# A bias as three bfloat16 rows, earlier running sums in linear attention, and a logits product moved into the stage before it

## The chip, the cores and the metric

The kernel runs on one core of a Trainium2 chip. The metric is the device time of one execution in microseconds (us); the kernel before took 1679.05 us, the median of 3 runs (1679.04 to 1679.32). PE is TensorE, PEld its weight loads, DVE is VectorE, ACT ScalarE, POOL GpSimd, SP SyncE.

## The reference

Two transformer layers with adaptive layer norm work on x of 4 x 1024 tokens and 128 columns. Layer 0 is linear attention and then a mixture of 8 experts; layer 1 is an attention with predicted future keys and then a mixture of 64 experts whose weights are Kronecker products, once up (32x32 to 64x64) and once down. What the change touches, cut to its core:

```python
# layer 0, linear attention: 16 heads, 4 features for Q and K, 8 columns of V for each
Q = phi(x @ wq + bq); K = phi(x @ wk + bk); V = x @ wv + bv      # phi(x) = elu(x) + 1
kv  = cumsum(einsum('bhtf,bhtg->bhtfg', K, V), axis=time)
Z   = 1 / (einsum('bhtf,bhtf->bht', Q, cumsum(K, axis=time)) + 1e-6)
out = einsum('bhtf,bhtfg->bhtg', Q, kv) * Z
x   = x + gate * (out @ wo + bo)
# layer 1, Kronecker experts, used for up and then, on gelu(up), for down
logits = x_flat @ W_router.T;  vals, idx = top_k(logits, 2);  probs = softmax(vals)
Y = einsum('nkoi,nij,nkpj->nkop', A[idx], x, B[idx]);  out = einsum('nkop,nk->nop', Y, probs)*scale + bias
```

## The kernel before

The program is a row of stages, and a barrier of all engines stands between two of them: `setup`, `linear_attention`, `experts`, four stages of layer 1's attention and its experts' input, then `route` (up), `kronecker_up`, `down_logits`, `route` (down), `kronecker_down`. Within a stage each engine runs its own list of instructions in the order in which the code is written, and semaphores tie the lists together.

`setup` (L98) loads the condition vectors and their matrices `WMOD` and x on SP's queue, the projections on ACT's queue, and the query, key and value biases into row 0 of `BQKV`, which DVE has cleared. From L162 on a chain of ACT, DVE and PE makes the shifts, scales and gates.

`linear_attention` (L283) takes 8 chunks of 128 tokens of all 4 batches. Most steps run by halves of two batches (`HALF_BATCHES`). For chunk i, PE turns the normalised x (L251), multiplies it by `WQKV` (L510) and adds the bias by a second product of a matrix of ones with `BQKV` (L511), which is zero but for row 0; all operands are float32. DVE makes the features `PHI` and the products of keys and values `KVP` (`features`, L348 and L301). PE makes the running sums within the chunk on top of the sums so far (L523 to L526, `cum_mm`). DVE multiplies them by the queries (`products`, L363, L365), reduces and divides (`outputs`, L374 to L387). PE adds the later part to the sums so far (L535), turns the output (L251 on `O`), and multiplies it by `WO` (L546); DVE adds `bo` (`projected`, L397), and POOL gates it and adds it to x (L450, L453). DVE also makes the layer norm's statistics of chunk i+2 (`stats`, L322, L329) and applies those of chunk i+1 (`apply`, L338), for which POOL raises the variance to the power -0.5 (`rstd`, L432, L437). The order by chunk on DVE is: products of half 0, apply (i+1), products of half 1, outputs, features (i+1), projected of half 0, stats (i+2), projected of half 1. On PE: sums of chunk i, then turn and QKV of chunk i+1, the later part of i, the turned output and the projection of i.

`kronecker_up` (L2142) ends with `product(q)` for 8 blocks of 32 pairs (L2183); DVE scales and adds the bias (L2241), ACT applies gelu (L2260), and POOL copies each block in another layout into `HL` (L2216). Meanwhile SP loads the down router's weights `WD` and the down tables A and B. `down_logits` (L2478), a stage of its own, multiplies `WD` by `HL` in 128 products of 256 columns (L2499), while ACT, DVE and POOL split the two tables into two bfloat16 parts each (`Split`, L1978); at its end ACT copies the logits to `LT` (L2508).

Of the kernel before, what the change touches and what calls it, by code (L numbers as in the profile page):

```python
# [23 lines left out]
P = 128  # L24
# [73 lines left out]
def setup(nc, m, c, dram):  # L98

    loaded, cond_loaded, bias_set = m.sem("loaded"), m.sem("cond_loaded"), m.sem("bias_set")  # L100
# [3 lines left out]
    bias = [(c.BQKV[0:1, 0:64], dram["L0_attn_bq"].rearrange("(o n) -> o n", o=1)),  # L104
            (c.BQKV[0:1, 64:128], dram["L0_attn_bk"].rearrange("(o n) -> o n", o=1)),
            (c.BQKV[0:1, 128:256], dram["L0_attn_bv"].rearrange("(o n) -> o n", o=1))]
# [12 lines left out]
    with nc.Block() as block:  # L119

        @block.sync
        def _(sp):
            for dst, src in cond:
                sp.dma_start(dst, src).then_inc(cond_loaded, 16)
            sp.dma_start(c.X[:, :, :], dram["L0_attn_x"].rearrange("b (n p) d -> p (b n) d", p=P)
                         ).then_inc(loaded, 16)
            sp.wait_ge(bias_set, 1)
            for dst, src in bias:
                sp.dma_start(dst, src).then_inc(loaded, 16)
            sp.wait_ge(loaded, 16 * (len(loads) + 1 + len(bias)))  # L130
# [27 lines left out]
        def _(act):  # L158
            for dst, src in loads:
                act.dma_start(dst, src).then_inc(loaded, 16)  # L160
# [13 lines left out]
        def _(dve):  # L174
            nc.vector.memset(c.BQKV[:, :], 0.0).then_inc(bias_set, 1)
# [107 lines left out]
def linear_attention(nc, m, c, dram):  # L283
# [20 lines left out]
    with nc.Block() as block:  # L304
# [10 lines left out]
        def _(dve):  # L315
# [108 lines left out]
        def _(pool):  # L424
# [17 lines left out]
            for i in range(NC):  # L442
                for h, half, _ in HALF_BATCHES:
# [3 lines left out]
                                            ).then_inc(s["k_sum"], 1)  # L447
                for h, half, _ in HALF_BATCHES:
# [6 lines left out]
                    if h == 0 and i + 2 < NC:  # L455
                        rstd(i + 2)
# [37 lines left out]
        def _(pe):  # L494
# [8 lines left out]
            def qkv(i):  # L503
                for h, half, batches in HALF_BATCHES:
# [7 lines left out]
                    last.then_inc(s["qkv_mm"], 1)  # L512

            turn(0)
            qkv(0)
            for i in range(NC):
                more = i + 1 < NC
                for h, half, batches in HALF_BATCHES:
                    pe.wait_ge(s["phi"], nth(i, h))
                    pe.wait_ge(s["k_sum"], 2 * i + h if i else 1)  # L520
                    pe.wait_ge(s["kv_dve"], nth(i, h))
                    kp = c.PS[:, h, 0:128]
                    nc.tensor.matmul(kp, c.UPTO[:, :], c.PHI[:, half, 64:128], start=True, stop=False)  # L523
                    nc.tensor.matmul(kp, c.ONES[:, :], c.KSUM[:, half, :], start=False, stop=True)
                    for b in batches:
                        last = nc.tensor.matmul(c.PS[:, 4 + b, :], c.UPTO[:, :], c.KVP[:, i % 2, b, :],  # L526
                                                start=(i == 0), stop=True, skip_group_check=True)
                    last.then_inc(s["cum_mm"], 1)
# [9 lines left out]
                for h, half, batches in HALF_BATCHES:  # L538
# [3 lines left out]
                    turn_half(nc, c, 2 + h, 256, c.O, batches).then_inc(s["o_turned"], 1)  # L542
                for h, half, batches in HALF_BATCHES:
# [1304 lines left out]
E1 = 64  # L1848
# [293 lines left out]
def kronecker_up(nc, m, c, dram):  # L2142

    names = ("w_mm", "w_out", "gath_mm", "gath_dve", "gath_act", "one_mm", "t_out", "two_mm", "y_out", "x_laid",
             "gelu_out")
    s = {n: m.sem("ku_" + n) for n in names}
    HOT = c.OHT[:, :, :].rearrange("p k (s r n) -> p k s r n", s=NSB, r=2)

# [42 lines left out]

    with nc.Block() as block:
# [16 lines left out]
        def _(pool):  # L2209
# [4 lines left out]
            for q in range(NQ):  # L2214
                pool.wait_ge(s["gelu_out"], q + 1)
                nc.gpsimd.tensor_copy(c.HL[:, q, :, :], c.HD[:, q * GROUP:(q + 1) * GROUP, :].rearrange("p n o -> p o n"))  # L2216

        @block.vector
        def _(dve):
# [18 lines left out]
            for q in range(NQ):  # L2238
# [3 lines left out]
                                               ALU.mult, ALU.add).then_inc(s["y_out"], 1)  # L2242

        @block.scalar
        def _(act):
# [11 lines left out]
            for q in range(NQ):  # L2257
                act.wait_ge(s["y_out"], q + 1)
                h = c.HD[:, q * GROUP:(q + 1) * GROUP, :]
                nc.scalar.activation(h, h, ACT.Gelu).then_inc(s["gelu_out"], 1)  # L2260

        @block.tensor
        def _(pe):
# [214 lines left out]
def down_logits(nc, m, c):  # L2478

    mm = m.sem("dl_mm")  # L2480
    split = Split(nc, m, c, "dl", rows_down(c), c.down_loaded, 8)
    with nc.Block() as block:

        @block.gpsimd
        def _(pool):
            split.subtract_second(pool)

        @block.vector
        def _(dve):
            split.subtract_first(dve)  # L2490

        @block.tensor
        def _(pe):
            pe.wait_ge(c.wd_loaded, 16 * 2 * NQ)
            for o in range(64):
                y = 64 * (o % 2)
                for r in range(2):
                    z = 64 * r
                    last = nc.tensor.matmul(c.PS[y:y + 64, 1 + r, 0:PAIRS].rearrange("p (q n) -> p q n", q=NQ),  # L2499
                                            c.WD[z:z + 64, o, :], c.HL[z:z + 64, :, o, :],  # L2500
                                            start=(o < 2), stop=(o >= 62))
            last.then_inc(mm, 1)

        @block.scalar
        def _(act):
            split.round_off(act)
# [190 lines left out]
```

## Time and profile before

| | |
|---|---|
| time, median of 3 runs | 1679.05 us |
| time of the profiled execution | 1673.22 us |
| its span, first to last instruction | 1671.5 us |
| mean granted TensorE clock | 0.932 |
| PE busy | 1448.9 us (87%) |
| DVE busy | 1121.1 us (67%) |
| ACT busy | 702.0 us (42%) |
| POOL busy | 414.5 us (25%) |

The span is what the trace covers. The profiled execution took 1.72 us more than its span, and 5.83 us less than the median of the timed runs. The shares are means over stages that differ: `linear_attention` lies from 17.9 to about 156 us, `kronecker_up` and `down_logits` end at about 1535 and 1554 us.

### The profile page before, as it was taken

What the parts mean: (1) busy time and instruction counts of PE and PEld (TensorE: products, weight loads), DVE (VectorE), ACT (ScalarE), POOL (GpSimd) and SP (SyncE); (2) the same over time, 40 slices, a digit from 0 to 9 for tenths busy, and PEclk for the clock granted to TensorE, in tenths of its full rate; (3) what the DMA queues carried; (4) which work ended last, traced back from release to release, by engine and by line L of the source; (5) the groups of instructions that cost most, each with busy time, mean ns of one, the idle gap of its engine ahead of it and who ended that gap; (6) DMA issues with size and microseconds to landing.
All of it is one profiled execution on the core that took longest, in us unless ns stands there. A gap on an engine that the chain in (4) does not pass through costs nothing. (4 is left out here: it accounts for less than half of the span.)

```text
span 1671.5 us, 36037 instructions
## 1 busy us (share of the span) xinstructions
PE 1448.9 (87%) x13060; PEld 883.3 (53%) x13060; DVE 1121.1 (67%) x2654; ACT 702.0 (42%) x949; POOL 414.5 (25%) x717
## 2 busy tenths in 40 slices
PE   6895999999999788499999989999967864697797
PEld 4553666666666444134434334434327762696697
DVE  5996555555556698687868768778637755464467
ACT  2211233333223255436656556566644423425214
POOL 1332000000000254413222222322323441608302
PEclk9997999999999899679999999999989986898799
DMA  5000000000000154411201211120012226221203
GB/s 169 1 1 1 0 1 0 0 0 0 0 0 0 47 169 150 98 31 26 35 22 21 37 26 21 22 39 2 3 57 95 95 66 163 56 55 41 52 4 54
DMA packets 91543, 69.35 MB, mean 41 GB/s; under 512 B 49781, under 2 KB 72054, under 8 KB 91126
## 3 DMA queue, kind: packets, MB, share of 16 engines
q1 hardware_dynamic: 90662, 66.94, 16.1%
q8 instruction: 101, 1.65, 0.4%
q14 instruction: 60, 0.49, 0.1%
q10 hardware_dynamic: 720, 0.26, 0.1%
HBM read 43.66 MB, written 23.13 MB: 40 GB/s over the span
## 5 line engine op out<-in xcount | busy, mean ns | idle before, releaser
L1267 DVE TENSOR_REDUCE MP<-PS 128x1 f32<-128x512 f32 (+3 forms) x768 | 382.9, 551 | 103.5 <-PE PS L1408 64.4
L1384 ACT ACTIVATE PT<-PS 128x1024 f32<-128x1024 f32 (+3 forms) x384 | 290.1, 811 | 161.2 <-PE PS L1454 160.5
L1404 PE MATMUL PS<-KS,QS 96*128 96x512 bf16 (+3 forms) x768 | 240.1, 346 | 28.4 <-DMA KS<-qk_parts 21.3
L1454 PE MATMUL PS<-QS,KS 99*128 99x512 bf16 (+3 forms) x768 | 189.7, 331 | 14.6 <-issue 7.8
L1352 POOL TENSOR_SCALAR_AFFINE_SELECT PT<-PT 128x256 f32<-128x256 f32 x256 | 102.0, 407 | 369.0 <-ACT PT L1384 367.3
L716 ACT ACTIVATE SG<-PS 128x1024 f32<-128x1024 f32 x72 | 73.7, 1023 | 259.6 <-PE PS L759 259.5
L1404 PEld LDWEIGHTS PS<-KS,QS 96*128 96x128 bf16 x768 | 71.1, 98 | 203.6 <-DVE MP L1267 112.4
L664 DVE TENSOR_TENSOR HH<-PS,SG 128x1024 f32<-128x1024 f32 x72 | 88.1, 1224 | 132.8 <-PE PS L765 132.7
L1431 PE MATMUL PS<-PT,VG 128*32 128x512 f32 (+3 forms) x1536 | 163.7, 498 | 5.9 <-POOL PT L1352 5.5
L748 PEld LDWEIGHTS PS<-WD,HH 128*128 128x128 f32 x1152 | 138.7, 192 | 30.6 <-issue 30.6
L748 PE MATMUL PS<-WD,HH 128*128 128x128 f32 x1152 | 138.9, 275 | 0.0
L759 PE MATMUL PS<-HT,WG 128*128 128x512 f32 x288 | 137.9, 602 | 0.0
L765 PE MATMUL PS<-HT,WU 128*128 128x512 f32 x288 | 136.4, 596 | 0.0
L1408 PE MATMUL PS<-LATER,IDENTB 128*128 128x128 bf16 x512 | 113.1, 229 | 0.0
L1454 PEld LDWEIGHTS PS<-QS,KS 99*128 99x128 bf16 x768 | 63.7, 99 | 65.6 <-ACT PT L1384 26.0
L656 DVE SCALAR_TENSOR_TENSOR Y<-PS,CW,Y 128x128 f32<-128x128 f32 x256 | 72.1, 344 | 32.5 <-PE PS L748 32.5
L765 PEld LDWEIGHTS PS<-HT,WU 128*128 128x128 f32 x288 | 54.4, 191 | 71.3 <-issue 65.8
L233 POOL TENSOR_TENSOR VE<-MV,EPS 128x2 f32<-128x2 f32 x16 | 3.1, 195 | 314.1 <-DVE MV L225 314.1
L759 PEld LDWEIGHTS PS<-HT,WG 128*128 128x128 f32 x288 | 50.4, 193 | 38.8 <-issue 38.8
L2183 PE MATMUL PS<-TB,HD 64*64 64x64 f32 x2048 | 61.0, 218 | 2.7 <-ACT TB L2250 1.2
L2183 PEld LDWEIGHTS PS<-TB,HD 64*64 64x64 f32 x2048 | 60.4, 135 | 3.6 <-DVE TB L2224 2.9
L1431 PEld LDWEIGHTS PS<-PT,VG 128*32 128x32 f32 x1536 | 30.5, 108 | 56.6 <-issue 33.2
(308 smaller groups left out, 2403.6 us busy)
## 6 DMA issues: line engine op xcount, KB each, us to landing
future_v<-VF SPq DMA_DIRECT2D x8, 1024.0 KB, 4.3
VF<-future_v SPq DMA_DIRECT2D x8, 1024.0 KB, 6.4
qk_parts<-PARTS SPq DMA_DIRECT2D x24, 256.0 KB, 2.6
QS<-qk_parts SPq DMA_DIRECT2D x96, 64.0 KB
KS<-qk_parts SPq DMA_DIRECT2D x96, 64.0 KB
XR<-ht_mid SPq DMA_DIRECT2D x8, 512.0 KB, 18.4
h<-H SPq DMA_DIRECT2D x8, 256.0 KB, 2.3
H<-h SPq DMA_DIRECT2D x8, 256.0 KB, 2.9
```

The source lines that it names most:

```text
L664: nc.vector.tensor_tensor(c.HH[:, e % 2, :, :], c.PS[:, 4:6, :], c.SG[:, e % 2, :, :], ALU.mult).then_inc(mul_done, 1)
L748: last = nc.tensor.matmul(c.PS[:, OUT_BANK[e], b * P:(b + 1) * P], c.HH[:, e % 2, k, b * P:(b + 1) * P], c.WD[:, e, k, :], start=(k == 0), ...
L759: last = nc.tensor.matmul(c.PS[:, 2 * (e % 2) + k, :], c.WG[:, e, k * P:(k + 1) * P], HT, start=True, stop=True)
L765: last = nc.tensor.matmul(c.PS[:, 4 + k, :], c.WU[:, e, k * P:(k + 1) * P], HT, start=True, stop=True)
L1267: nc.vector.reduce_max(c.MP[:, t, half, h:h + 1], c.PS[:, max_bank(u), 0:w], X_AXIS).then_inc(max_taken, 1)
L1352: nc.gpsimd.affine_select(out=diagonal, in_=diagonal, compare_op=ALU.is_ge, fill=0.0, base=0, pattern=[[0, 2], [1, P]], channel_multiplier ...
L1384: nc.scalar.activation(c.PT[:, u % 2, p, :, 0:w], c.PS[:, 2 * p:2 * p + 2, 0:w], ACT.Exp).then_inc(exp_done, 1)
L1404: last = nc.tensor.matmul(c.PS[:, bank, 0:w], c.QS[0:KM, slot, h, t * P:(t + 1) * P], c.KS[0:KM, slot, h, 512 * half:512 * half + w], star ...
L1408: last = nc.tensor.matmul(c.PS[:, bank, w - P:w], c.IDENTB[:, :], c.LATER[:, :], start=False, stop=True)
L1431: last = nc.tensor.matmul(c.PS[32 * h:32 * h + 32, 6, o:o + w], c.VG[:, g % 2, s, h, :], c.PT[:, u % 2, h // 2, h % 2, 0:w], start=(s == 0 ...
L1454: mm = nc.tensor.matmul(c.PS[:, h, 0:w], c.KS[0:KA, g, h, s * P:(s + 1) * P], c.QS[0:KA, g, h, first:first + w], start=True, stop=True)
L2183: last = nc.tensor.matmul(c.PS[z:z + 64, 4 * (q % 2) + bank, slot * 64:slot * 64 + 64], c.HD[z:z + 64, n, :], c.TB[z:z + 64, n, :], start= ...
```

## The change

Three parts.

1. The bias. `BQKV` now gets the biases in all 128 rows, by three loads at the head of ACT's queue instead of the end of SP's. DVE splits them into bfloat16 parts in `BPART`: rows 0, 32 and 64 hold the rounded bias, the rounded rest, and the rounded rest of that. `BONES` is bfloat16 and has ones in rows 0, 32 and 64 only. The bias product is then one in bfloat16, `BONES` by `BPART`.
2. The order in `linear_attention`. PE makes the running sums of half 0 of chunk i+1 ahead of the output projection of chunk i; DVE does stats, then the products of that half, then both `projected`. POOL raises both powers of chunk i+2 ahead of the two gatings of chunk i.
3. The stage `down_logits` is gone. Its products stand at the end of PE's list in `kronecker_up`, in two halves of 128 columns each; the first needs four of the eight copied blocks, the second all. The split of the tables stands at the end of ACT's and DVE's lists; the second subtraction is DVE's instead of POOL's, and the copy of the logits goes before the last cast.

```diff
 def setup
-    bias = [(c.BQKV[0:1, 0:64], dram["L0_attn_bq"].rearrange("(o n) -> o n", o=1)),
+    bias = [(c.BQKV[:, 0:64], dram["L0_attn_bq"].partition_broadcast(P)),
...
         def _(sp):
-            sp.wait_ge(bias_set, 1)
-            for dst, src in bias:
-                sp.dma_start(dst, src).then_inc(loaded, 16)
...
         def _(act):
+            for dst, src in bias:
+                act.dma_start(dst, src).then_inc(bias_loaded, 16)
             for dst, src in loads:
                 act.dma_start(dst, src).then_inc(loaded, 16)
...
         def _(dve):
-            nc.vector.memset(c.BQKV[:, :], 0.0).then_inc(bias_set, 1)
+            dve.wait_ge(bias_loaded, 16 * 3)
+            nc.vector.tensor_copy(c.BPART[:, :], c.BQKV[:, :]).then_inc(bias_parts, 1)
+            dve.wait_ge(bias_parts, 1)
+            for o, n in ((32, 32), (64, 64)):
+                nc.vector.tensor_tensor(c.BQKV[o:o + n, :], c.BQKV[o:o + n, :], c.BPART[o:o + n, :], ALU.subtract
+                                        ).then_inc(bias_parts, 1)
...
+            nc.vector.memset(c.BONES[:, :], 0.0).then_inc(bias_parts, 1)
+            dve.wait_ge(bias_parts, 6)
+            for o in range(0, 96, 32):
+                nc.vector.memset(c.BONES[o:o + 1, :], 1.0)
             dve.wait_ge(silu_done, 1)
 def linear_attention, DVE
+            products(0, 0)
             for i in range(NC):
                 more = i + 1 < NC
-                products(i, 0)
                 if more:
                     apply(i + 1)
                 products(i, 1)
...
-                projected(i, 0)
                 if i + 2 < NC:
                     stats(i + 2)
+                if more:
+                    products(i + 1, 0)
+                projected(i, 0)
                 projected(i, 1)
 POOL
+                if i + 2 < NC:
+                    rstd(i + 2)
                 for h, half, _ in HALF_BATCHES:
                     pool.wait_ge(s["y"], nth(i, h))
...
-                    if h == 0 and i + 2 < NC:
-                        rstd(i + 2)
 PE
-                        last = nc.tensor.matmul(o, c.ONES[:, :], c.BQKV[:, :], start=False, stop=True)
+                        last = nc.tensor.matmul(o, c.BONES[:, :], c.BPART[:, :], start=False, stop=True)
...
+            sums(0, 0)
             for i in range(NC):
                 more = i + 1 < NC
-                for h, half, batches in HALF_BATCHES:
...
+                sums(i, 1)
...
+                if more:
+                    sums(i + 1, 0)
                 for h, half, batches in HALF_BATCHES:
                     pe.wait_ge(s["o_out"], nth(i, h))
 def kronecker_up
+    def logits(sb, blocks):
+        for o in range(64):
+            y = 64 * (o % 2)
+            for r in range(2):
+                z = 64 * r
+                last = nc.tensor.matmul(
+                    c.PS[y:y + 64, 1 + r, sb * SB:(sb + 1) * SB].rearrange("p (q n) -> p q n", n=GROUP),
+                    c.WD[z:z + 64, o, :], c.HL[z:z + 64, blocks, o, :], start=(o < 2), stop=(o >= 62))
+        return last
 DVE
+            split.subtract_first(dve)
+            for n, (rows, two, low) in enumerate(split.tables):
+                dve.wait_ge(split.low, n + 1)
+                nc.vector.tensor_tensor(low[0:E1, :], rows[0:E1, :], low[0:E1, :], ALU.subtract)
 ACT
+            act.wait_ge(c.down_loaded, 16 * 8)
...
+            nc.scalar.copy(two[E1:P, :], rows[E1:P, :])
+            act.wait_ge(s["logit_mm"], NSB)
+            nc.scalar.copy(c.LT[:, :].rearrange("p (r n) -> p r n", r=2), c.PS[:, 1:3, 0:PAIRS])
+            rows, two, low = split.tables[1]
+            nc.scalar.copy(two[E1:P, :], rows[E1:P, :])
 PE
+            pe.wait_ge(c.wd_loaded, 16 * 2 * NQ)
+            pe.wait_ge(s["y_out"], NQ - 1)
+            for sb in range(NSB):
+                blocks = slice(sb * NQ // NSB, (sb + 1) * NQ // NSB)
+                pe.wait_ge(s["laid"], (sb + 1) * NQ // NSB)
+                logits(sb, blocks).then_inc(s["logit_mm"], 1)
-def down_logits(nc, m, c):
...
-            m.stage(down_logits, c)
```

On PE, in `linear_attention`, the end of one chunk and the start of the next before the change (KVP by LOWER is the later part, IDENT and O the turned output, WO and OT the projection, the rows with UPTO and ONES the running sums):

```order
L535 MATMUL PS<-KVP,LOWER 128x512 x4
L251 MATMUL PS<-IDENT,O 128x128 x4
L546 MATMUL PS<-WO,OT 128x128 x4
L523 MATMUL PS<-PHI,UPTO 128x128
L524 MATMUL PS<-KSUM,ONES 128x128
L526 MATMUL PS<-KVP,UPTO 128x512 x2
L523 MATMUL PS<-PHI,UPTO 128x128
```

and after it, the same place:

```order
L555 MATMUL PS<-KVP,LOWER 128x512 x4
L265 MATMUL PS<-IDENT,O 128x128 x4
L536 MATMUL PS<-PHI,UPTO 128x128
L537 MATMUL PS<-KSUM,ONES 128x128
L539 MATMUL PS<-KVP,UPTO 128x512 x2
L568 MATMUL PS<-WO,OT 128x128 x4
L536 MATMUL PS<-PHI,UPTO 128x128
```

The sums of half 0 of the next chunk have passed the projection; those of half 1 stay behind it. On DVE, from the features of the next chunk (PHI, KVP) on, before the change:

```order
L348 SCALAR_TENSOR_TENSOR PHI<-NEG,POSV 128x256
L301 TENSOR_TENSOR KVP<-PHI,PS 128x512 x2
L397 TENSOR_TENSOR Y<-PS,BO 128x256
L322 BN_STATS ST<-X 128x6 x4
L329 BN_AGGR MV<-ST 128x2 x4
L397 TENSOR_TENSOR Y<-PS,BO 128x256
L363 TENSOR_TENSOR PROD<-PS,PHI 128x512 x2
L365 TENSOR_TENSOR KPROD<-PS,PHI 128x128
L338 TENSOR_SCALAR XN<-X,MV,RSTD 128x128 x4
```

and after it:

```order
L362 SCALAR_TENSOR_TENSOR PHI<-NEG,POSV 128x256
L315 TENSOR_TENSOR KVP<-PHI,PS 128x512 x2
L336 BN_STATS ST<-X 128x6 x4
L343 BN_AGGR MV<-ST 128x2 x4
L377 TENSOR_TENSOR PROD<-PS,PHI 128x512 x2
L379 TENSOR_TENSOR KPROD<-PS,PHI 128x128
L411 TENSOR_TENSOR Y<-PS,BO 128x256 x2
L352 TENSOR_SCALAR XN<-X,MV,RSTD 128x128 x4
```

Both `projected` (Y) now stand behind the products PROD and KPROD. On ACT, at the end of `kronecker_up`, after the change (the casts stood behind a barrier before, with the copy to LT last):

```order
L2300 ACTIVATE HD<-HD 128x2048 x8
L2303 CAST TWO<-XR 128x2048 x2
L2306 CAST LOW<-XR 64x2048 x2
L2308 CAST TWO<-XR 64x2048
L2310 COPY LT<-PS 128x512
L2312 CAST TWO<-XR 64x2048
```

One cast is now behind the copy of the logits.

## Rows read from the trace of the kernel before

**Rows 1.** Windows: stretch, us, busy us (and instructions) by engine, clock, DMA, GB/s.

```profile
92.10:107.57 15.47, 13.96 (x58) 8.61 (x57) 14.35 (x37) 3.47 (x10) 5.51 (x11) 1.00 0.01 1
```

**Rows 2.** Timeline of DVE in that chunk: start us, us, instruction, idle before it.

```profile
92.10 1.29 DVE L363 TENSOR_TENSOR PROD<-PS,PHI 128x512 f32<-128x512 f32 x2 [0.82 <-PE PS L526]
...
93.50 2.14 DVE L338 TENSOR_SCALAR XN<-X,MV,RSTD 128x128 f32<-128x128 f32 x4
...
103.58 1.28 DVE L301 TENSOR_TENSOR KVP<-PHI,PS 128x512 f32<-128x512 f32 x2
104.95 0.43 DVE L397 TENSOR_TENSOR Y<-PS,BO 128x256 f32<-128x256 f32 x1
105.30 0.86 DVE L322 BATCH_NORM_STATS2 ST<-X 128x6 f32<-128x128 f32 x4
...
106.36 0.39 DVE L397 TENSOR_TENSOR Y<-PS,BO 128x256 f32<-128x256 f32 x1
```

**Rows 3.** Timeline of PE in the following chunk.

```profile
110.50 0.44 PE L251 MATMUL PS<-IDENT,XN 128*128 128x128 f32 x2 [0.81 <-DVE XN L338]
...
112.37 0.59 PE L511 MATMUL PS<-BQKV,ONES 128*128 128x256 f32 x2
...
115.40 3.60 PE L535 MATMUL PS<-KVP,LOWER 128*128 128x512 f32 x8
...
119.67 1.16 PE L546 MATMUL PS<-WO,OT 128*128 128x128 f32 x8 [0.24 <-ACT OT L491]
```

**Rows 4.** Timeline of the first chunk, several engines.

```profile
23.28 1.06 PE L511 MATMUL PS<-BQKV,ONES 128*128 128x256 f32 x2
26.09 0.38 ACT L478 ACTIVATE NEG<-PS 128x256 f32<-128x256 f32 x1 [1.62 <-PE PS L511]
27.24 1.29 DVE L301 TENSOR_TENSOR KVP<-PHI,PS 128x512 f32<-128x512 f32 x2
28.67 0.46 PE L523 MATMUL PS<-PHI,UPTO 128*128 128x128 f32 x2 [0.73 <-DVE KVP L301]
31.11 1.29 DVE L363 TENSOR_TENSOR PROD<-PS,PHI 128x512 f32<-128x512 f32 x2 [0.70 <-PE PS L526]
```

**Rows 5.** Timeline of DVE, the last chunk's products.

```profile
138.50 1.29 DVE L363 TENSOR_TENSOR PROD<-PS,PHI 128x512 f32<-128x512 f32 x2 [1.74 <-PE PS L526]
140.66 1.29 DVE L363 TENSOR_TENSOR PROD<-PS,PHI 128x512 f32<-128x512 f32 x2 [0.68 <-PE PS L526]
```

**Rows 6.** Setup: timeline of ACT, and ACT's DMA queue from 0 to 22 us.

```profile
6.62 0.21 ACT L162 ACTIVATE COND<-COND 128x8 f32<-128x8 f32 x1 [2.13 <-DMA WMOD<-in_L_wmod]
...
q10 hardware_dynamic: 720, 0.26, 4.9%
```

**Rows 7.** Timeline, end of `kronecker_up` to the down `route`, several engines.

```profile
1506.35 21.00 PE L2183 MATMUL PS<-TB,HD 64*64 64x64 f32 x691 [0.22 <-issue]
1528.00 7.36 POOL L2216 COPY TB<-HD 128x2048 f32<-128x2048 f32 x2 [0.20 <-ACT HD L2260]
1529.77 1.91 ACT L2260 ACTIVATE HD<-HD 128x2048 f32<-128x2048 f32 x1 [1.83 <-DVE HD L2241]
1536.16 16.78 PE L2499 MATMUL PS<-TB,XR 64*64 64x256 f32 x256 [8.82 <-PEq L72]
1553.01 0.59 ACT L2508 COPY LT<-PS 128x512 f32<-128x512 f32 x1 [4.97 <-PE PS L2499]
1554.31 1.08 PE L2125 MATMUL PS<-II,LT 128*128 128x64 f32 x8 [1.36 <-PEq L72]
```

**Rows 8.** Groups by line, 1495 to 1555 us: count | busy us, mean ns | idle.

```profile
L1999 DVE TENSOR_TENSOR XR<-XR,TWO 128x2048 f32<-128x2048 f32 x2 | 4.5, 2289 | 8.3 <-ACT TWO L1990 8.3
L1993 ACT CAST LOW<-XR 64x2048 bf16<-64x2048 f32 x2 | 3.8, 1899 | 0.6 <-DVE XR L1999 0.6
```

**Rows 9.** Windows, columns as in rows 1.

```profile
1343.00:1351.00 8.00, 6.15 (x44) 5.63 (x44) 2.54 (x6) 2.90 (x5) 3.55 (x5) 1.00 0.01 3
...
1536.00:1537.00 1.00, 0.84 (x8) 0.61 (x12) 0.00 (x0) 0.86 (x1) 0.00 (x0) 0.50 0.00 0
```

More of the change, by code:

```diff
@@ L98, in setup @@
 def setup(nc, m, c, dram):
-    loaded, cond_loaded, bias_set = m.sem("loaded"), m.sem("cond_loaded"), m.sem("bias_set")
+    loaded, cond_loaded = m.sem("loaded"), m.sem("cond_loaded")
+    bias_loaded, bias_parts = m.sem("bias_loaded"), m.sem("bias_parts")
     silu_done, bc_done, masks = m.sem("silu_done"), m.sem("bc_done"), m.sem("masks")
@@ L126, in _ @@
                          ).then_inc(loaded, 16)
-            sp.wait_ge(bias_set, 1)
-            for dst, src in bias:
-                sp.dma_start(dst, src).then_inc(loaded, 16)
-            sp.wait_ge(loaded, 16 * (len(loads) + 1 + len(bias)))
+            sp.wait_ge(loaded, 16 * (len(loads) + 1))
         @block.gpsimd
@@ L174, in _ @@
         def _(dve):
-            nc.vector.memset(c.BQKV[:, :], 0.0).then_inc(bias_set, 1)
+            dve.wait_ge(bias_loaded, 16 * 3)
[4 more added lines that the diff above has]
+                                        ).then_inc(bias_parts, 1)
+            dve.wait_ge(bias_parts, 3)
+            for o, n in ((32, 32), (64, 64)):
+                nc.vector.tensor_copy(c.BPART[o:o + n, :], c.BQKV[o:o + n, :]).then_inc(bias_parts, 1)
+            dve.wait_ge(bias_parts, 5)
+            nc.vector.tensor_tensor(c.BPART[64:128, :], c.BQKV[64:128, :], c.BPART[64:128, :], ALU.subtract)
+            nc.vector.memset(c.BONES[:, :], 0.0).then_inc(bias_parts, 1)
+            dve.wait_ge(bias_parts, 6)
+            for o in range(0, 96, 32):
+                nc.vector.memset(c.BONES[o:o + 1, :], 1.0)
             dve.wait_ge(silu_done, 1)
@@ L510, in qkv, with sums @@
                         nc.tensor.matmul(o, c.HT[:, b, :], c.WQKV[:, :], start=True, stop=False)
-                        last = nc.tensor.matmul(o, c.ONES[:, :], c.BQKV[:, :], start=False, stop=True)
+                        last = nc.tensor.matmul(o, c.BONES[:, :], c.BPART[:, :], start=False, stop=True)
                     last.then_inc(s["qkv_mm"], 1)
+            def sums(i, h):
+                half, batches = HALF_BATCHES[h][1:]
+                pe.wait_ge(s["phi"], nth(i, h))
+                pe.wait_ge(s["k_sum"], 2 * i + h if i else 1)
+                pe.wait_ge(s["kv_dve"], nth(i, h))
+                kp = c.PS[:, h, 0:128]
+                nc.tensor.matmul(kp, c.UPTO[:, :], c.PHI[:, half, 64:128], start=True, stop=False)
+                nc.tensor.matmul(kp, c.ONES[:, :], c.KSUM[:, half, :], start=False, stop=True)
+                for b in batches:
+                    last = nc.tensor.matmul(c.PS[:, 4 + b, :], c.UPTO[:, :], c.KVP[:, i % 2, b, :],
+                                            start=(i == 0), stop=True, skip_group_check=True)
+                last.then_inc(s["cum_mm"], 1)
             turn(0)
             qkv(0)
+            sums(0, 0)
             for i in range(NC):
                 more = i + 1 < NC
-                for h, half, batches in HALF_BATCHES:
[L519 to L528, printed above, removed]
+                sums(i, 1)
                 if more:
@@ L2144, in kronecker_up @@
     names = ("w_mm", "w_out", "gath_mm", "gath_dve", "gath_act", "one_mm", "t_out", "two_mm", "y_out", "x_laid",
-             "gelu_out")
+             "gelu_out", "laid", "logit_mm")
     s = {n: m.sem("ku_" + n) for n in names}
     HOT = c.OHT[:, :, :].rearrange("p k (s r n) -> p k s r n", s=NSB, r=2)
+    split = Split(nc, m, c, "ku", rows_down(c), c.down_loaded, 8)
     def gather(table, n):
@@ L2260, in _ @@
                 nc.scalar.activation(h, h, ACT.Gelu).then_inc(s["gelu_out"], 1)
+            act.wait_ge(c.down_loaded, 16 * 8)
+            for rows, two, low in split.tables:
+                nc.scalar.copy(two, rows).then_inc(split.first, 1)
+            for n, (rows, two, low) in enumerate(split.tables):
+                act.wait_ge(split.rest, n + 1)
+                nc.scalar.copy(low[0:E1, :], rows[0:E1, :]).then_inc(split.low, 1)
+            rows, two, low = split.tables[0]
+            nc.scalar.copy(two[E1:P, :], rows[E1:P, :])
[3 more added lines that the diff above has]
+            nc.scalar.copy(two[E1:P, :], rows[E1:P, :])
         @block.tensor
@@ L2475, in _ @@
                 product(q, c.TB, c.HD).then_inc(s["two_mm"], 1)
-def down_logits(nc, m, c):
[L2480 to L2506, printed above, removed]
-            act.wait_ge(mm, 1)
-            nc.scalar.copy(c.LT[:, :].rearrange("p (r n) -> p r n", r=2), c.PS[:, 1:3, 0:PAIRS])
 class Tiles:
```

8 lines of the change are left out of this document (5 added, 3 removed).

## The prediction, made before the changed kernel ran

> **What bounds the kernel now.** I read the page's table by engine first: no engine bounds the whole span, so each touched stage has to be read by itself. Then windows cut at DVE's first product of a chunk, then the timelines of DVE and PE in the same chunk, then the end of `kronecker_up`.
>
> In linear attention one chunk takes 15.47 us, PE is busy 13.96 and DVE 14.35 of it, at the full clock of 2.4 GHz [rows 1]. Neither is saturated: they hand the work round. DVE waits 0.82 us for PE's running sums before its first product, and is a little held up again before it adds `bo` [rows 2]; PE waits 0.81 us for the normalised x and 0.24 for the copied output [rows 3]. So the chunk is a loop through both engines, and what ends DVE's wait is PE's place in line: the sums of half 0 stand behind the projection.
>
> At the other place PE ends its products at 1527.35, POOL its last two layout copies at 1535.36, a barrier follows, and the logits run from 1536.16 to 1552.94. The copy to `LT` at 1553.01 ends the stage and the down `route` starts PE at 1554.31 [rows 7]. PE has been idle for 8.82 us there and starts at 1.2 GHz [rows 9].
>
> **Linear attention, order.** With the new order DVE has, between the end of the features of half 0 and the products, the features of half 1 and the stats. In start-to-start times (records of DVE overlap by 0.08: 0.43 long at 104.95, the next at 105.30) that is 0.45 + 1.20 for the features (a PHI, and KVP's 1.28 less 0.08), and 1.06 for the stats (105.30 to 106.36) [rows 2], in all 2.71 us. What PE needs from the end of KVP to DVE's first product is 2.67 us: KVP starts at 27.24 and is through at 28.44, PE starts at 28.67, DVE at 31.11 [rows 4]. The two nearly agree, and PE is free in time: it waits for KVP, having done the turned output about 1 us before. So DVE's wait disappears, and DVE becomes the bound of the chunk. It is then late on nothing: the projection is done 1.0 us after the sums and wanted after 1.4 us of products; the powers, two of about 0.95 us each, begin with the stats and are wanted 2.1 to 3.2 us later.
>
> What goes for each of the six middle chunks is 15.47 - (106.36 + 0.34 - 92.10) = 0.87 us ahead of the products, and 104.95 - 103.58 - 1.20 = 0.17 ahead of `projected` [rows 1, 2]: 1.04 x 6 = 6.2 us. The last chunk has no stats to cover the wait. Before, it took 1.74 + 0.68 us of waits there [rows 5] and 0.18 ahead of `projected`, 2.6 in all. Now it waits 2.67 - 1.65 = 1.0 for half 0, and for half 1 until PE has done the projection (1.0) and the second sums (2.2), less the 2.1 that DVE has to do: 1.1. It gains 0.5 to 0.7; I take 0.6. DVE's apply stays at 2.14 us, since POOL's gatings run beside it before and after. Bounds of the order: 2.5 us if half of each wait stays (PE's sums late by 0.4 us per chunk), 9 us if apply also runs partly alone.
>
> **The bias product.** In float32 it costs PE 0.43 us at full clock: 7 products from 112.37 to 115.40 [rows 3]. In bfloat16 I take a quarter, 0.11; the rows do not show a 128-wide one here, so the bounds are nothing saved and 0.43 saved. Four per chunk take 1.3 us off PE. That is worth nothing more in the steady chunk, where DVE is now the bound; it is what lets PE be early. In the first chunk it is on the path: PE is at 1.2 GHz, so a float32 product takes twice 0.43, 0.86 (the record has 1.06, with its tail) [rows 4], and the exp of half 0 waits for two of them and starts at 26.09. Both become 0.65 shorter, and the first sums follow: 2 x 0.65 = 1.3 us. Bounds: 0 (the clock rises so much later as the products are earlier) and 1.7.
>
> **Setup.** The three broadcast loads are 384 packets ahead of the others. ACT's queue has 720 packets that take 4.9% of 16 engines over 22 us, 24 ns each [rows 6]: 384 x 24 / 16 = 0.6 us of all engines while the condition matrices load, which is what ACT waits for at 6.62. The rest of the stage hangs on that. I take 0.5 us of loss, bounds 0 and 1.0. DVE's split of the bias, some 3 us of small instructions, lies under this wait, and PE wants DVE's broadcasts only 2.5 us after it. The stage no longer waits for the bias at the end of SP's queue, but that was not last.
>
> **The logits.** PE goes on at 1527.4 at full clock, four blocks being copied. The 691 records of products of 64 columns took 21.00 us, 0.0304 each and 0.061 for a product of two [rows 7]; two quadrants worked at a time there, four do in the logits, so 128 columns need no longer: 128 x 0.060 = 7.7 us a half, and 6.85 if only the columns count. The first half ends at 1535.1, the second starts at POOL's last copy, 1535.4, and ends at 1543.1. ACT starts its casts at 1531.7 behind gelu [rows 7]: two first parts and two low parts of 1.90 each, the first pair to 1535.5, the second behind DVE's subtractions of 2.29 [rows 8] (to 1540), one second cast (to 1541.9), the logits' copy 0.6 (to 1543.8), and the last cast to 1545.7. DVE is done by 1542.7. With the barrier as before (1554.31 less 1553.60) `route` starts at 1546.4 instead of 1554.3: 7.9 us. It starts 3.3 us after PE's last product instead of 1.4, perhaps at the low clock; that is 0.4 us on its four products (1.08 us now at full clock) [rows 7]. Net 7.5 us. Bounds: 5.5 and 9.
>
> POOL's copies and DVE's subtractions of two SBUF tensors now overlap for 1.8 us, in which the row of apply (2.14 us for four with POOL at work) is the nearest sign of a slowdown. The Trainium skill, VectorE: DVE Perf Modes, section Two Vector instructions with no wait between them, has the second SBUF read interface shared with GpSimd; by it the sum would lose up to about 1 us here, and no row shows such a subtraction beside POOL.
>
> **The sum.** 6.2 + 0.6 + 1.3 - 0.5 + 7.5 = 15.1 us. Against the profiled execution of 1673.22 us (span 1671.5) that is 1658.1, against the median of the timed runs, 5.8 us higher, 1679.05 - 15.1 = 1664.0. A change of under 0.2%, 3.4 us, could not be told from none.
>
> **The rivals.**
>
> (a) The handover stays. PE's sums come late after all, because the qkv products of the next chunk are held by `products` of half 1 or the later-part products reach past DVE's KVP. For it: the margin is only 2.71 against 2.67 us. Against it: PE's list is 1.3 us shorter. The order then gives 2.5 instead of 6.8: 4.3 us less, 1668.3.
>
> (b) Halving the logits doubles their number, and if a product of 128 columns costs as much as one of 256 (16.78 us for 128 of them, a third of that at the low clock; some 14 us without it) each half takes 14 us. The logits end at 1556.4 and the stage 1.9 + 0.7 + 0.6 later, 1559.6: a loss of 5.3 where 7.5 was gained. 1664.0 + 12.8 = 1676.8. Against it: 64-column products took 0.061 us with two quadrants.
>
> (c) The other side: TensorE's clock falls in linear attention. PE's busy time falls from 13.96 to 12.7 us of a chunk of 14.4, with one gap of about 1 us. At 1.2 GHz a chunk needs 25 us of PE, 11 us more. From the second such chunk on the change is lost; with two it gives 1664.0 + 22 = 1686. Against it: a stretch of 8 us with PE busy for only 6.15 kept the full clock [rows 9], and the clock was still full in the gaps of 0.8 us. The Trainium skill, TensorE: Matmul & The Clock Gate, section A second HAM failure mode: psum-queue depth-cycling, says that frequent small idle times between groups of matmuls can make the clock swing; by it this case has a chance of its own, and this trace, with gaps in each chunk at a clock of 1.00, speaks against it here.
>
> (d) Better than the sum: the logits at 6.85 a half, apply partly alone, no loss in setup: 4 us more, 1660.
>
> **How the numbers follow.** Forecast 0.68; (a) 0.14; (b) 0.04; (c) 0.03; (d) 0.11. The range takes in (d) and most of (a), 1659 to 1669.5. Faster by over 0.2% are the forecast, (a) and (d), 0.93; within 0.2% is (b), 0.04; slower is (c), 0.03.
>
> **What would show it.** Right: DVE busy without a wait on PE between chunks and about 14.4 us from one first product to the next; the first exp near 25 us; PE's logits in two groups of 7 to 8 us, the second behind POOL's last copy; PE's first product of the down route about 15 us earlier in the span. Wrong: a wait of DVE on the sums of half 0 in each chunk (a), logits of over 20 us (b), a granted clock under 0.9 between 45 and 130 us (c), or ACT's silu in setup later than 7.6 us. The prediction as a whole is wrong if experts or attention, which are not touched, move by more than 1 us.

## The result, and the profile after

| | before | after |
|---|---|---|
| time, median | 1679.32 us (5 runs, 1679.04 to 1679.75) | 1670.93 us (5 runs, 1668.67 to 1675.04) |
| ratio, 95% interval | | 0.9953 (0.9936 to 0.9969) |
| profiled execution, its span | 1673.22, 1671.5 us | 1670.93, 1669.2 us |
| DVE busy | 1121.1 us | 1134.0 us |
| mean granted clock | 0.932 | 0.928 |

The change gained 8.4 us where 15.1 were forecast; 1670.9 lies above the range's end of 1669.5. Timed again beside other runs (10 executions) it took 1671.43 us against 1677.48, a ratio of 0.9968 (0.9951 to 0.9984): 5.4 to 8.4 us is what can be said. In these later comparisons single executions of the kernel before lay between 1673.3 and 1685.8 us, so a few us are told better by stage than by the whole.

Times of the stages in one profiled execution each, from the first instruction of a stage to that of the next (us). "End of up" runs from the end of the last gelu to the first instruction of the down route, and is part of "up and logits". "Untouched" is from `experts` to the up route's end.

```
                        setup  linear att.  untouched  up and logits  (end of up)  down route
before                  17.04    144.24      1270.3       121.87        22.59        13.03
after                   20.34    140.48      1275.7       113.73        15.66        13.90
after, timed again      19.49    140.96      1272.6       116.36        15.44        13.90
bias alone              19.25    139.33      1272.3       119.51        21.57        13.04
order alone             17.57    142.19      1272.9       119.98        21.27        13.03
logits alone            17.41    144.24      1271.1       116.55        15.66        13.90
```

Between before and after the touched stages gained -3.3 + 3.8 + 8.1 - 0.9 = 7.7 us. The untouched ones took 5.3 us more, close to the 5.8 us by which the profiled execution of the kernel before lay under its timed runs. "Up and logits" is 121.87, 119.51 and 119.98 us in three traces with its old code, so the trace that the prediction used was the longest of them. Against the other two the stage gained about 6 us and not 8.1.

A middle chunk of linear attention after the change, as windows (columns as in [rows 1]):

```profile
106.41:121.62 15.21, 12.57 (x55) 7.13 (x54) 15.00 (x38) 3.58 (x10) 5.46 (x10) 1.00 0.01 2
45.00:130.00 85.00, 70.19 (x296) 40.12 (x295) 83.91 (x204) 20.61 (x58) 32.72 (x60) 1.00 0.00 1
```

It takes 15.21 us instead of 15.47 [rows 1], though DVE is busy for 15.00 of them and waits for nobody: the new order did what it was to do. The clock is full, so rival (c) is out. The timeline of the same chunk, DVE, POOL and PE:

```profile
106.41 1.25 DVE L377 TENSOR_TENSOR PROD<-PS,PHI 128x512 f32<-128x512 f32 x2
106.71 0.71 POOL L453 TENSOR_TENSOR RSTD<-VE,HALF 128x2 f32<-128x2 f32 x1
107.66 0.70 POOL L453 TENSOR_TENSOR RSTD<-VE,HALF 128x2 f32<-128x2 f32 x1
107.78 0.75 DVE L411 TENSOR_TENSOR Y<-PS,BO 128x256 f32<-128x256 f32 x2
108.33 0.72 POOL L468 TENSOR_TENSOR Y<-Y,MROW 128x256 f32<-128x256 f32 x1
108.44 2.98 DVE L352 TENSOR_SCALAR XN<-X,MV,RSTD 128x128 f32<-128x128 f32 x4
109.13 0.72 POOL L471 TENSOR_TENSOR X<-X,Y 128x256 f32<-128x256 f32 x1
109.81 0.72 POOL L468 TENSOR_TENSOR Y<-Y,MROW 128x256 f32<-128x256 f32 x1
110.61 0.72 POOL L471 TENSOR_TENSOR X<-X,Y 128x256 f32<-128x256 f32 x1
111.34 1.27 DVE L377 TENSOR_TENSOR PROD<-PS,PHI 128x512 f32<-128x512 f32 x2
111.47 0.44 PE L265 MATMUL PS<-IDENT,XN 128*128 128x128 f32 x2 [1.05 <-DVE XN L352]
```

The 0.82 us wait of [rows 2] is gone, but `apply`, the four subtractions of L352, now takes 2.98 us instead of 2.14. All four of POOL's gatings stand beside it. They begin at 108.33, as soon as the first `projected` is done, because the powers are out of their way. The last subtraction ends at 111.42, 0.09 us after the last gating (110.61 + 0.72). The second and the fourth subtraction by themselves:

```profile
109.06 0.88 DVE L352 TENSOR_SCALAR XN<-X,MV,RSTD 128x128 f32<-128x128 f32 x1
110.54 0.88 DVE L352 TENSOR_SCALAR XN<-X,MV,RSTD 128x128 f32<-128x128 f32 x1
```

Both start 0.07 us before a gating (109.13, 110.61), and both still end 0.09 us behind it. All four subtractions end in this way, each behind a gating of its own.

Setup: timeline of ACT and PE, then a window, ACT's queue and a load of SP's with its time to landing:

```profile
8.59 0.21 ACT L162 ACTIVATE COND<-COND 128x8 f32<-128x8 f32 x1 [1.89 <-DMA WMOD<-in_L_wmod]
14.98 1.49 PE L219 MATMUL PS<-WMOD,CB 128*128 128x384 f32 x2
...
4.00:5.00 1.00, 0.00 (x0) 0.00 (x0) 0.00 (x0) 0.00 (x0) 0.00 (x0) 1.00 0.28 72
...
q10 hardware_dynamic: 1152, 0.39, 7.5%
WMOD<-in_L_wmod SPq DMA_DIRECT2D x2, 384.0 KB, 5.9
```

The silu starts 1.97 us later than in [rows 6]. `WMOD` lands 5.9 us after its issue, 4.0 before. The DMA engines are not full meanwhile: a share of 0.28 between 4 and 5 us, where it was 1.03 before. What the three broadcast loads cost is not the time of their packets. Another 1.3 us went to PE. Its first pairs of products in L219 took 1.49 and 1.11 us, where a later pair takes 0.81 and the kernel before had 0.81 from the first pair on. The granted clock reads 1.00 there in both traces, so the rows do not say what slowed them.

The first and last chunk:

```profile
27.86 0.38 ACT L494 ACTIVATE NEG<-PS 128x256 f32<-128x256 f32 x1
...
136.78 1.29 DVE L377 TENSOR_TENSOR PROD<-PS,PHI 128x512 f32<-128x512 f32 x2 [0.93 <-PE PS L539]
139.84 1.29 DVE L377 TENSOR_TENSOR PROD<-PS,PHI 128x512 f32<-128x512 f32 x2 [0.91 <-PE PS L539]
```

The exp starts 6.65 us into the stage, where [rows 4] had 26.09 - 17.90 = 8.19; the waits of the last chunk are 1.8 us instead of 2.4 [rows 5]. The end of `kronecker_up`, POOL, ACT, DVE and PE:

```profile
1535.25 3.68 ACT L2303 CAST TWO<-XR 128x2048 bf16<-128x2048 f32 x2
1535.75 3.78 POOL L2251 COPY TB<-HD 128x2048 f32<-128x2048 f32 x1
1537.16 4.52 DVE L2021 TENSOR_TENSOR XR<-XR,TWO 128x2048 f32<-128x2048 f32 x1 [3.77 <-ACT TWO L2303]
1539.59 7.22 PE L2222 MATMUL PS<-TB,XR 64*64 64x128 f32 x256 [1.59 <-POOL TB L2251]
1541.71 1.90 ACT L2306 CAST LOW<-XR 64x2048 bf16<-64x2048 f32 x1 [2.78 <-DVE XR L2021]
1548.35 1.89 ACT L2312 CAST TWO<-XR 64x2048 bf16<-64x2048 f32 x1
1551.04 1.94 PE L2147 MATMUL PS<-II,LT 128*128 128x64 f32 x8 [4.23 <-PEq L72]
```

A half of the logits takes 7.22 us. The first subtraction takes 4.52 us where [rows 8] had 2.29, and ends 2.15 us after POOL's copy. The route's product takes 1.94 us at the low clock.

### The profile page after: what moved, and what is told of

The parts are those of the page before. It is cut to its first block and busy times, and to the rows that moved or that the text cites. A ratio compares the mean times of both kernels' runs of the same rounds, so it can differ in the third digit from the quotient of the medians.

```text
span 1669.2 us, 36471 instructions
## 1 busy us (share of the span) xinstructions
PE 1444.4 (87%) x13284; PEld 878.2 (53%) x13284; DVE 1134.0 (68%) x2665; ACT 703.2 (42%) x949; POOL 406.2 (24%) x715
```

## The experiments

Twelve kernels ran, each compared with the kernel before on the same chip (medians 1678.3, 1678.0 and 1677.5 us). My theory after the result: DVE's subtractions cannot run beside a POOL instruction that reads tensors; and the bias loads at the head of ACT's queue hold up the other loads, those of SP's queue too. The rival: the order leaves a bound on PE or POOL, and setup is late for having more to load.

**The parts alone.** The first kernel is the one before with part 1 only.

> The kernel before with the bias part alone. By the reading of the two traces (linear attention starts 3.3 us later behind the three broadcast loads, its first chunk gives back 1.5, its middle chunks nothing, since there PE's bias products stand beside DVE's outputs) it is slower: 1679.3 + 3.3 - 1.5 = 1681.1 us, and linear attention's first instruction starts near 21.2 us instead of 17.9. By the prediction's own prices (0.5 lost, 1.3 gained) it would be 1678.5 us, with the start at 18.4.

Measured: 1675.12 us, ratio 0.9975 (0.9962 to 0.9989). Faster, where I expected slower: setup lost 2.2 us, but linear attention fell from 144.24 to 139.33, 4.9 us and not 1.5. Its windows and timeline of DVE:

```profile
105.07:119.76 14.69, 12.90 (x55) 7.38 (x55) 14.15 (x37) 3.58 (x10) 5.54 (x11) 1.00 0.01 2
...
90.69 1.29 DVE L377 TENSOR_TENSOR PROD<-PS,PHI 128x512 f32<-128x512 f32 x2 [0.82 <-PE PS L540]
105.07 1.28 DVE L377 TENSOR_TENSOR PROD<-PS,PHI 128x512 f32<-128x512 f32 x2
106.46 0.59 DVE L352 TENSOR_SCALAR XN<-X,MV,RSTD 128x128 f32<-128x128 f32 x2
107.39 1.54 DVE L352 TENSOR_SCALAR XN<-X,MV,RSTD 128x128 f32<-128x128 f32 x2 [0.33 <-POOL RSTD L451]
```

In five of the six middle chunks a shorter bias product alone takes the wait away (the one from 90.69 still has it), and `apply` then runs its first half without a gating beside it, in 0.59 us. That chunk takes 14.69 us, half a microsecond less than with both parts. So much of what the prediction had put down to the order was to be had by less work for PE, 12.90 us of the chunk instead of 13.96.

> The kernel before with the new order in linear attention alone, the bias product still in float32. If the four subtractions of a chunk are held by POOL's gatings (2.98 us instead of 2.14), a middle chunk takes 15.2 us and the sum is 6 x 0.27 + 0.6 = 2.2 us: 1677.1 us. By the prediction's price (1.04 a chunk) it would be 1679.3 - 6.8 = 1672.5. Rival: the four float32 bias products (1.3 us more of PE in a chunk) take the place of the wait and nothing is gained, 1679 us.

Measured: 1679.35 us, 0.9992 (0.9974 to 1.0009): no difference. The stage took 142.19 us, 2.05 less, as the first reading said (2.2), and `apply` 2.97 us. The timed gain is smaller still, within its interval.

> The kernel before with the logits in the up product's stage alone. The two traces give 8.6 us between the two routes and 1.0 us given back where PE comes to the route with its clock down: 1679.3 - 7.6 = 1671.7 us. The prediction's price is nearly the same, 1671.8. Rival: if the 8.6 us were partly a shift of the clock between two profiled executions, the timed gain is 5 us or less, 1674 us or more.

Measured: 1671.56 us, 0.9965 (0.9948 to 0.9982), 5.9 us by the ratio (interval 3.0 to 8.7), where I expected 7.6. The end of up took 15.66 us, as in the changed kernel, against 21.3 to 22.6 with the old code, and the route 13.90 against 13.03.

**Setup.** The loads at the end of SP's queue, and the split ahead of the gates' bounding:

```diff
-            for dst, src in bias:                       # head of ACT's queue
-                act.dma_start(dst, src).then_inc(bias_loaded, 16)
+            for dst, src in bias:                       # end of SP's queue
+                sp.dma_start(dst, src).then_inc(bias_loaded, 16)
```

> The changed kernel with the three broadcast bias loads moved from the head of ACT's queue to the end of SP's, and VectorE's split of the bias moved behind the copies that the setup's products wait for. If the loads at the head are what holds the modulation weights (landing 5.9 us after their issue instead of 4.0), ACT's silu starts near 6.6 us instead of 8.6, linear attention near 18 us instead of 21.2, and the time is 1670.9 - 3 = 1668 us. Rival: the loads hold the weights wherever they stand, since they share the 16 DMA engines (silu still near 8.5 us, 1671 us), or VectorE's split now comes late at the setup's end and costs 1 to 2 us there (1669.5 us).

Measured: 1675.71 us, 0.9983 (0.9970 to 0.9997), setup 22.09 us. ACT's and DVE's timelines:

```profile
6.96 0.21 ACT L162 ACTIVATE COND<-COND 128x8 f32<-128x8 f32 x1 [2.47 <-DMA WMOD<-in_L_wmod]
16.22 0.29 DVE L187 CAST BPART<-BQKV 128x256 bf16<-128x256 f32 x1 [5.72 <-DMA BQKV<-in_L_attn_bv]
```

The silu is back at 6.96 us, so the place of the loads does hold the weights. But behind x the bias lands at 16.2 us, and the bounding of the gates now stood behind that: a worse mistake than the one mended. PE's first pairs of products took 1.49 and 1.03 us here, although the silu was early, and 0.85 in the kernel with the bias alone, although it was late (8.59 us). So the 1.3 us that PE lost in the changed kernel's trace is not tied to the change. Next, the loads behind the five others of ACT's queue and the split last of all:

> The changed kernel with the three broadcast bias loads behind the five other loads of ACT's queue, and VectorE's split of the bias at the very end of its setup work (behind the bounding of the gates). In the last run on this the loads stood at the end of SP's queue: the silu started at 6.96 us, so their place does hold the weights, but the bias landed at 16.2 us and the gates' bounding stood behind it. Here the setup should take 17.0 to 17.5 us against 20.3 in the changed kernel, and the time is 3 us lower, 1668 us. Rival: three more loads anywhere in the first microseconds keep the weights from landing (silu at 8 us or later), and the setup stays at 19 us or more.

Measured: silu at 6.87 us, setup 18.09 us. The theory holds to 0.6 us over the 17.5 us expected; that rest is DVE's split, 3.2 us from 15.01 on, which now ends the stage. Timed it was 1670.80 us, 0.9958 (0.9941 to 0.9976), no better than the changed kernel. In its profiled execution the untouched stages took 1281 us, the inputs of the attention 131.1 instead of 128.3 and the attention 558.3 instead of 556.4. That is larger than what was mended, in code that is the same.

**DVE beside POOL.** The subtractions of chunk i+2 ahead of the two output additions, where POOL has only powers left:

```diff
                 if more:
                     products(i + 1, 0)
+                if i + 2 < NC:
+                    apply(i + 2)
                 projected(i, 0)
```

(`apply(1)` goes ahead of the loop and the old call out of it.)

> The changed kernel with the four subtractions of chunk i+2 moved ahead of the two output additions of chunk i, where POOL has only its two powers left. If POOL's four gatings are what stretches them to 2.98 us, they take 1.1 to 1.3 us (0.3 each, at most 0.4 of wait for the second power), the chunk falls from 15.2 to 13.7 us, linear attention from 140.5 to 130 us and the time by 10 us to 1661 us. Rival: PE or the second power's wait takes the room, a chunk of 14.8 us or more and a gain under 3 us.

Measured: 1660.38 us (5 runs, 1658.05 to 1670.28), 0.9903 (0.9870 to 0.9937); the stage took 130.51 us. Windows, then the timeline of POOL and DVE:

```profile
99.92:113.42 13.50, 12.50 (x55) 7.15 (x54) 13.22 (x38) 3.47 (x10) 5.74 (x10) 1.00 0.01 2
...
114.68 0.75 POOL L454 TENSOR_TENSOR RSTD<-VE,HALF 128x2 f32<-128x2 f32 x1
114.79 1.27 DVE L352 TENSOR_SCALAR XN<-X,MV,RSTD 128x128 f32<-128x128 f32 x4
```

The theory's numbers: 13.5 us a chunk, 10 us in all. The rows also narrow the theory. POOL's power (L454) reads two tensors too, and lasts 0.75 us, but the subtractions beside it kept their 0.34 us. It works on 2 columns, the gatings on 256 and the sums of the keys on 128. So being under way is not enough; why the power holds nobody, no run here separates. To separate POOL from the place in DVE's list, POOL's gatings were to wait for the subtractions, with DVE's order untouched.

> The changed kernel where POOL's gatings of chunk i wait until the four subtractions of chunk i+1 are done; nothing else moves. If it is POOL's instructions beside them that stretch the subtractions, these take 1.1 to 1.3 us in place of 2.98, and the chunk 13.5 to 13.9 us: 1661 us. Rival: the subtractions are slow by themselves in this place (2.9 us again, 1671 us), or the gatings, now later, stretch VectorE's next two-input work as much as they did the subtractions (chunk 15 us, no gain).

Measured: 1672.31 us, 0.9973 (0.9955 to 0.9992), `apply` 2.98 us again. This tells nothing of the theory: the wait named chunk i+1, whose subtractions are long done when chunk i is gated. It serves as a repeat of the changed kernel. With the right chunk:

```diff
+                if i + 2 < NC:
+                    pool.wait_ge(s["normed"], nth(i + 2, 1))
                 for h, half, _ in HALF_BATCHES:
                     pool.wait_ge(s["y"], nth(i, h))
```

> As the run with the held gatings, which named the subtractions one chunk too early, so that its wait had always passed already: now POOL's gatings of chunk i wait for the subtractions of chunk i+2, which run beside them in the changed kernel. If POOL's instructions stretch the subtractions, these take 1.1 to 1.3 us in place of 2.98 and the chunk 13.5 to 14.2 us, the time 1661 to 1664 us. Rival: the subtractions take 2.9 us here too, then their length comes from their place or their operands and not from POOL (1671 us).

Measured: 1667.29 us, 0.9940 (0.9922 to 0.9958), the stage 131.51 us, a chunk 13.68. DVE does the same instructions in the same order, and POOL too. All 32 subtractions of the stage, by line (min/median/max ns), first in the kernel before:

```profile
L338 DVE TENSOR_SCALAR XN<-X,MV,RSTD x32: 333/487/881, 20.0 to 126.2; 128x128 f32<-128x128 f32 x32
```

in the changed kernel:

```profile
L352 DVE TENSOR_SCALAR XN<-X,MV,RSTD x32: 336/760/884, 23.3 to 125.8; 128x128 f32<-128x128 f32 x32
```

and with the gatings held back:

```profile
L352 DVE TENSOR_SCALAR XN<-X,MV,RSTD x32: 335/341/347, 22.7 to 116.4; 128x128 f32<-128x128 f32 x32
```

0.34 us alone, up to 0.88 beside POOL, and no spread left once POOL waits. The rival falls. In time this kernel gained less than its stage, 4.1 us against the changed kernel timed beside it (1671.43) where the stage gives 9: its untouched stages took 1280.9 us in its trace, 5.2 more. Why, stays open. With `apply` moved, the untouched stages were long in the trace too (1279.0 us), but there the timed runs show the whole gain.

The trace of the kernel with the gatings held back also has the reverse, POOL held by DVE:

```profile
106.62 0.42 DVE L401 TENSOR_TENSOR O<-NUM,REC 128x256 f32<-128x256 f32 x1
106.72 0.64 POOL L462 TENSOR_TENSOR KSUM<-KSUM,PHI 128x128 f32<-128x128 f32 x1
```

DVE's product of two SBUF tensors began 0.10 us earlier and kept its time; POOL's sum took 0.64 us, where the one before it took 0.46.

**The old order with the short bias.** The mended setup and the new logits, with linear attention as before:

> The changed kernel with linear attention in the order of the kernel before, and the setup as in the kernel with the loads behind the others. With the bias part alone the middle chunks took 14.7 us and the stage 139.3 us, with both parts 15.2 and 140.5. So without the new order it should be 1.2 us faster in that stage and 3 in the setup: 1670.9 - 4.2 = 1666.7 us. Rival: the order pays and the difference of the stages was the clock's, then it is slower than the mended kernel with the new order, by up to 1 us a chunk.

Measured: 1667.54 us, 0.9936 (0.9913 to 0.9959), the stage 139.34 us, and 141.01 in the mended kernel with the new order. The new order is a loss of 1.7 us as long as `apply` stands beside the gatings.

**The tables' split.** ACT's cast of the first table's second half on POOL:

```diff
+            pool.wait_ge(s["laid"], NQ)
+            pool.wait_ge(split.rest, 1)
+            nc.gpsimd.tensor_copy(two[E1:P, :], rows[E1:P, :])
```

> The changed kernel with the second cast of the first down table (64 partitions, 1.90 us on ACT) on POOL, which has nothing left there. It starts beside VectorE's second subtraction over 2048 elements (2.28 us alone; the first took 4.52 us with 2.4 us of a POOL copy beside it). If POOL stretches such subtractions wherever they meet, the second takes 3.5 us or more and the 1.9 us that ACT saves come out as 0.5 or less: from the last gelu's end to the second route 15.2 us or more, against 15.65. Rival: the first subtraction was long for another reason, then the route starts 1.9 us earlier (13.8 us).

Measured: 1670.46 us, 0.9976 (0.9957 to 0.9995); end of up 15.46 us instead of 15.66. The timeline of DVE and POOL:

```profile
1538.71 2.28 DVE L2021 TENSOR_TENSOR XR<-XR,TWO 128x2048 f32<-128x2048 f32 x1
1538.93 3.82 POOL L2256 CAST TWO<-XR 64x2048 bf16<-64x2048 f32 x1 [2.29 <-DVE XR L2021]
1540.91 3.97 DVE L2286 TENSOR_TENSOR LOW<-XR,LOW 64x2048 bf16<-64x2048 f32 x1
```

The gain was lost as expected, but I had named the wrong victim. The second subtraction began before POOL's cast and kept its 2.28 us; it was the next one, which found POOL at work, that took 3.97. It ends 2.13 us after the cast (1542.75), as the first one in the changed kernel ends 2.15 us after POOL's copy. So the subtraction that comes second waits for the POOL instruction, and then takes nearly its usual time. POOL's cast itself began 0.22 us behind the second subtraction. How much of its 3.82 us was such a wait is open, as no run has this cast alone.

**All together,** with the last block for the logits copied by DVE instead of POOL:

> The changed kernel with three mends together: the bias loads behind the others and their split at the setup's end (setup 20.3 to 18.1 us), the subtractions of chunk i+2 ahead of the output additions (linear attention 140.5 to 130.5 us), and the last of the eight blocks laid out for the logits copied by VectorE, which waits there, instead of POOL (its copy ends near 2.3 us after the last gelu instead of 4.2, and the first table subtraction no longer has POOL beside it: 2.3 us instead of 4.52). The last is worth 1.8 us. Sum: 1670.9 - 2.2 - 10 - 1.8 = 1657 us. Rival: VectorE's copy takes as long as POOL's 3.78 us and delays the subtraction behind it, 0 to 1 us lost (1659.5 us).

Measured: 1658.10 us (1657.22 to 1663.11), 0.9891 (0.9874 to 0.9908), 19.4 us under the kernel before and 13 under the changed one. Setup 17.89, linear attention 130.52, end of up 14.78 us.

```profile
1529.43 2.09 DVE L2281 COPY TB<-HD 128x2048 f32<-128x2048 f32 x1 [1.98 <-ACT HD L2304]
1531.44 4.47 DVE L2022 TENSOR_TENSOR XR<-XR,TWO 128x2048 f32<-128x2048 f32 x2
1540.89 0.59 ACT L2314 COPY LT<-PS 128x512 f32<-128x512 f32 x1 [1.12 <-PE PS L2223]
```

Two subtractions now take 4.47 us (6.72 before). Of the 1.8 us only 0.9 come out (15.66 to 14.78): ACT then waits 1.12 us for PE's second half, which is the new bound. Over the early `apply` alone (0.9903, interval to 0.9870) the whole is not told apart by its time.

> The changed kernel again, beside these runs. Its stages should repeat: setup 20.3 us, linear attention 140.5, from the last gelu's end to the second route 15.6. If the 8.4 us of its first timing hold, it is 1670 to 1672 us. Rival: the untouched stages' clock moves it, 1673 us or more, and the true gain is nearer the 5.8 us that the touched stages sum to.

Measured: 1671.43 us, 0.9968 (0.9951 to 0.9984). The stages repeat within 1 us but for the up stage, 116.36 instead of 113.73 in the same code; its cause was not tested. The touched stages gain 5.5 us here over the trace of the kernel before, where the first trace gave 7.7 and the expectation said 5.8.

## Why the prediction was wrong, step by step

- **DVE's wait on PE's sums goes (order):** right. The stats and the features cover them, DVE is busy for 15.00 of 15.21 us, and rival (a) did not come.
- **"DVE's apply stays at 2.14 us, since POOL's gatings run beside it before and after":** this step failed. Before, two of the four gating instructions and the two short sums of the keys stood beside it; afterwards all four gatings do, and each subtraction waits for the POOL instruction that it meets: 2.98 us. It is 0.84 us in each of six chunks, 5.0 us, against a price of 6.8 for the whole order. The order alone gave 2.05 us in the stage, and on top of the short bias product it lost 1.7. The row was in [rows 2], but as a sum of four; its parts, 333 to 881 ns in one line, told that something outside stretched them. The prediction used the shared read interface on the tables' subtractions only.
- **The bias product:** the 1.3 us in the first chunk came as 1.5. "That is worth nothing more in the steady chunk" held only on top of the new order; alone it gave 4.9 us in the stage. The terms were not additive, and the order's share was counted too high.
- **The last chunk:** 0.6 us of waits less, right.
- **Setup, 0.5 us:** the second step that failed; 3.3 us in this trace, 2.5 in the repeat. I priced the packets' time. What counted is when `WMOD` lands, 1.9 us later with the engines mostly idle. Why three small loads on one queue delay a load on another was not tested. The sign named for it, the silu after 7.6 us, showed it (8.59), and the first exp came at 27.86 us and not near 25. The other 1.3 us of this trace, in PE's first pairs, is chance as far as the traces tell: the first pair took 0.81 to 1.49 us with an early silu and 0.85 to 1.49 with a late one.
- **The logits, 7.9 us:** 6.9 in this pair of traces (22.59 to 15.66), 5.5 to 7.2 over all traces with the same code. A half took 7.22 us where 7.7 were taken, so rival (b) did not come, but the first subtraction 4.52 instead of 2.29. That sets ACT's chain and the end. The route lost 0.9 and not 0.4 us: its first products took 1.94 us at a granted clock of 0.50, where they had 1.08 at 1.00.
- **The untouched stages** moved by 5.3 us, against the 1 us that the prediction allowed. With them, PE's first product of the down route came 3.3 us earlier in the span and not 15.

By the traces' terms the sum is 3.8 in linear attention, -3.3 in setup, 6.9 at the end of up and 1.2 earlier in that stage, -0.9 in the route: 7.7 us. The 1.2 is in unchanged code, whose length was 97.9 to 101.6 us over the traces, and is luck. What is missing of the 15.1 is 4.3 in linear attention (5.0 of `apply`, less 0.7 that its other terms came out better), 2.8 in setup (1.5 of the loads and 1.3 of chance in PE) and 0.5 in the route, less 0.2 in the up stage: 7.4 us.

The Trainium skill, SBUF — State Buffer, section Who interferes with whom, calls the port pair that VectorE and GpSimd share an exclusive lock: the one that issues first has it for its whole instruction and the other blocks. The traces agree for the gatings, the copies and the cast: the subtractions of 2.28 us alone end 2.13 and 2.15 us after the POOL instruction that they met, and one that came first keeps its 2.28. They do not agree for POOL's powers: one of 0.75 us held no subtraction (0.34 us beside it), and here the measurement decides. Nor do the starts in the profile tell which came first to within 0.1 us: two subtractions that start 0.07 us before their gating waited, while L401, 0.10 us before POOL's sum, did not. As an estimate by that rule, with the 0.72 us of a gating from the trace, the subtractions of L352 would have been bound to one for each gating, four times 0.72 us plus gaps, 3.0 us; 2.98 was measured.

## What to carry to other kernels

Before an order brings two engines' work together, look at the spread of a group's durations and not at its sum: 333 to 881 ns for one form on one line means that something beside it decides. Put such subtractions of VectorE, whose tensors are all in SBUF, where GpSimd has little to do: here that was worth 10 us, more than all of the change. To let GpSimd wait instead gave 9 us in the stage, but only 4 in the timed runs. And price a load at the head of a queue by when the other loads then land, not by its bytes.

## What was not expected of the hardware

- VectorE's products with an operand in PSUM (L377, 0.66 to 0.69 us each) and its reductions (1.21 us) took the same time with a GpSimd instruction beside them or not; the subtractions between SBUF tensors did not (0.34 to 0.88 us, 2.28 to 4.52 us).
- That holds beside GpSimd's gatings, sums and copies. Beside its powers of 0.7 us on 128x2 elements the subtractions took 0.33 to 0.35 us, as alone.
- Three broadcast loads of 0.13 MB together ahead of the others made `WMOD` land 1.9 us later while the DMA share between 4 and 5 us fell from 1.03 to 0.28.
- The attention's inputs took either 127.5 to 128.3 or 130.8 to 131.1 us, with the same code, in fourteen traces. What decides it was not tested.
